# Experts with hidden rows on the partitions: weights streamed tile by tile, no transposes of the activations, GpSimd's loop written out

**Trace summary.** How to read it: one execution, slowest core, us unless ns; L and a number is a source line. 1 busy time by engine, 2 the same in 40 slices (tenths; PEclk the granted TensorE clock), 3 DMA queues, 4 the chain that set the end, 5 groups by cost and what they waited for, 6 DMA issues and landing times. The chain is left out here.

```text
span 2308.2 us, 40333 instructions
## 1 busy us (share of the span) xinstructions
PE 1949.1 (84%) x11494; PEld 957.3 (41%) x11495; DVE 1459.4 (63%) x3201; ACT 1101.6 (48%) x2109; POOL 576.9 (25%) x625
## 2 busy tenths in 40 slices
PE   3698299999999999998499569999779539997785
PEld 3355112333232223222355354554555326665553
DVE  4666488888888788881566674442544537774443
ACT  2233417777677677778233423333333416665333
POOL 1454200000000000000255326666157400000365
PEclk7799659999999999999599789999799759998998
DMA  7011300000000000000011100000411121100013
GB/s 251 24 36 35 99 21 11 11 12 17 18 12 12 12 12 22 11 1 1 25 35 35 51 1 1 1 1 1 148 33 44 50 97 45 52 34 20 17 46 83
DMA packets 64085, 82.88 MB, mean 36 GB/s; under 512 B 10268, under 2 KB 49820, under 8 KB 63388
## 3 DMA queue, kind: packets, MB, share of 16 engines
q1 hardware_dynamic: 51803, 59.06, 7.8%
q0 software_dynamic: 9984, 20.47, 3.3%
q10 hardware_dynamic: 2112, 1.05, 0.2%
HBM read 58.28 MB, written 21.76 MB: 35 GB/s over the span
## 5 line engine op out<-in xcount | busy, mean ns | idle before, releaser
L1358 DVE TENSOR_REDUCE full_part_max<-ps 128x1 f32<-128x512 f32 x1024 | 635.3, 683 | 102.5 <-PE ps L1251 101.2
L1344 ACT ACTIVATE full_p<-ps 128x512 f32<-128x512 f32 x1024 | 538.9, 601 | 268.6 <-PE ps L1264 266.6
L1251 PE MATMUL ps<-full_ks,full_qs 72*128 72x512 bf16 x1024 | 403.7, 402 | 25.4 <-DMA full_ks<-ones_bf 25.4
L1264 PE MATMUL ps<-full_qs,full_ks 75*128 75x512 bf16 x1024 | 385.8, 387 | 9.7 <-issue 5.3
L1277 PE MATMUL ps<-full_p,full_vh 128*32 128x512 f32 x2048 | 276.2, 612 | 0.8 <-ACT full_p L1344 0.7
L1264 PEld LDWEIGHTS ps<-full_qs,full_ks 75*128 75x128 bf16 x1024 | 97.9, 98 | 315.3 <-ACT full_p L1344 236.9
L1251 PEld LDWEIGHTS ps<-full_ks,full_qs 72*128 72x128 bf16 x1024 | 101.0, 99 | 188.9 <-DVE full_part_max L1358 90.9
L1222 POOL COPY full_vh<-xn 128x128 f32 (+1 forms) x16 | 4.6, 293 | 678.9 <-PE ps L1277 678.8
L1358 DVE TENSOR_REDUCE window_top<-ps 128x1 f32<-128x384 f32 (+1 forms) x256 | 130.8, 536 | 68.4 <-PE ps L1242 68.2
L1344 ACT ACTIVATE window_p<-ps 128x384 f32<-128x384 f32 (+1 forms) x256 | 117.9, 480 | 112.2 <-PE ps L1242 107.6
L1749 POOL TENSOR_TENSOR wide_total<-wide_total,wide_p 128x512 f32<-128x512 f32 x112 | 142.9, 1276 | 71.4 <-ACT wide_p L1847 65.0
(11 more groups left out here) (542 smaller groups left out, 3252.8 us busy)
## 6 DMA issues: line engine op xcount, KB each, us to landing
full_qs<-parts_scratch SPq DMA_DIRECT2D x48, 96.0 KB
full_ks<-parts_scratch SPq DMA_DIRECT2D x16, 288.0 KB
window_qs<-parts_scratch SPq DMA_DIRECT2D x48, 96.0 KB
window_ks<-parts_scratch SPq DMA_DIRECT2D x16, 288.0 KB
L_w<-in_L_ffn_W SPq DMA_DIRECT2D x2, 2048.0 KB, 13.7
L_b<-in_L_ffn_b SPq DMA_DIRECT2D x2, 2048.0 KB, 11.7
parts_scratch<-full_in_parts SPq DMA_DIRECT2D x6, 512.0 KB, 5.1
xn_scratch<-xn SPq DMA_DIRECT2D x12, 256.0 KB, 2.3
```

Of the source, the lines that this page charges most:

```text
L1251: last = nc.tensor.matmul(bank, qs[t.s][0:ROWS, qt * P:(qt + 1) * P], ks[t.s][0:ROWS, keys], start=True, stop=not head.MASKED)
L1264: last = nc.tensor.matmul(bank, ks[t.s][:, kt * P:(kt + 1) * P], qs[t.s][:, queries], start=True, stop=not head.MASKED)
L1344: nc.scalar.activation(p[:, ring, p_cols], exp_bank(t, v)[:, 0:queries.stop - queries.start], ACT.Exp, scale=w.scale).then_inc(exp_ready, 1)
L1358: nc.vector.tensor_reduce(to[:, u:u + 1], max_bank(t, u)[:, 0:keys.stop - keys.start], AX.X, ALU.max).then_inc(max_taken, 1)
```

**Old kernel.**

- time before, median of 3 runs: 2311.94 us (2309.21 to 2313.14)
- the profiled execution, its own time: 2310.06 us
- its span in the profile: 2308.2 us
- PE, DVE, ACT, POOL busy: 1949.1, 1459.4, 1101.6, 576.9 us
- DMA: 82.88 MB, mean 36 GB/s
- first to last tile on TensorE: moe0a, moe0b: 79.2 to 216.4 us, 1147.1 to 1284.8 us
- first to last tile on TensorE: moe1a, moe1b: 1687.9 to 1797.7 us, 2169.4 to 2279.2 us
- start of the loads of y: moe0a, moe0b, moe1a, moe1b: 228.6, 1297.4, 1809.6, 2291.1 us

**Computes.**

```python
logits = xt @ Wr + br
pr, idx = jax.lax.top_k(logits, 2)
w = jax.nn.softmax(pr, axis=-1)
cw = jnp.einsum('tk,tke->te', w, jax.nn.one_hot(idx, 8))
for e in range(8):                       # D = 128, DFF = 512, float32
    h = jax.nn.silu(xt @ W1[e] + b1[e]) * (xt @ W2[e] + b2[e])
    y = y + (h @ W3[e] + b3[e]) * cw[:, e:e + 1]
```

**Change tried.** The hidden layer is computed with its rows on the partitions: the up projection's weights are the operand that is loaded, four blocks of 128 hidden rows, and the turned tile of 128 tokens streams through each. The result is what the down projection needs, so the turning of the activations and ScalarE's copy of them are gone. ScalarE copies the turned tile out of PSUM instead of VectorE. The bias is now one number a partition and hidden block, loaded in this form from DRAM, and spread over the 128 tokens by a step of zero. The up projections are no longer kept in SBUF: SyncE asks for those of each tile in a ring of four buffers, by a register with the tile's expert, and TensorE waits for them. The order of the steps in layer 1 is now that of layer 0 (a lag of one tile). GpSimd's loop over the tiles is written out, so it reads its row numbers from the tables themselves, without the copies of four columns. The loads of the attentions' weights go from the first stage to SyncE's queue behind the weights of moe0a's tiles.

```diff
...
             for dst, src in w.transfers:
-                sp.dma_start(dst, src).then_inc(m.weights_loaded, 16)
-            for dst, src in attention_transfers:
-                sp.dma_start(dst, src).then_inc(m.attn_loaded, 16)
+                sp.dma_start(dst, src, allow_slow_non_contiguous=True).then_inc(m.weights_loaded, 16)
...
-def experts(nc, m, name, w, after, out, rotary):
+def experts(nc, m, name, w, after, out, rotary, attention):
...
-    LAG = 1 if gated else 2
+    LAG = 1
...
-        take1 = sb("take1", [P, 2, RING], I32)
-        put1 = sb("put1", [P, 2, RING], I32)
         xsT = sb("xsT", [P, 2, P])
-        h1 = sb("h1", [P, 2, DFF])
-        h2 = sb("h2", [P, 2, DFF])
-        act1 = sb("act1", [P, 2, DFF])
-        aT = sb("aT", [P, 2, DFF])
+        h1 = sb("h1", [P, 2, FC, P])
+        h2 = sb("h2", [P, 2, FC, P]) if gated else None
+        act1 = sb("act1", [P, 2, FC, P])
+        w1 = sb("w1", [P, RING, DFF])
+        w2 = sb("w2", [P, RING, DFF]) if gated else None
         ys = sb("ys", [P, RING, D])
         y_in = [sb(f"y{k}", [P, NT, D]) for k in range(K)]
-        xT_ps, aT_ps, y_ps = m.ps[:, 4, 0:P], m.ps[:, 5, :], m.ps[:, 6, 0:D]
+        xT_ps, y_ps = m.ps[:, 4, 0:P], m.ps[:, 6, 0:D]
         tables = Rotary(nc, m, ctx) if rotary else None
         a = h2 if gated else act1
...
-            def finish_a(t):
-                pe.wait_ge(a_ready, t.j + 1)
-                if not t.is_at(0):
-                    pe.wait_ge(aT_copied, t.j)
-                for f in range(FC):
-                    last = nc.tensor.transpose(aT_ps[:, f * P:(f + 1) * P], a[:, t.s % 2, f * P:(f + 1) * P], m.ident[:])
-                last.then_inc(aT_ready, 1)
-
             def finish_y(t, known):
                 e = expert_of(pe, t, known)
-                pe.wait_ge(aT_copied, t.j + 1)
+                pe.wait_ge(a_ready, t.j + 1)
                 if not t.is_at(0):
                     pe.wait_ge(y_copied, t.j)
                 for f in range(FC):
-                    last = nc.tensor.matmul(y_ps, aT[:, t.s % 2, f * P:(f + 1) * P], w.w3_of(f, e),
-                                            start=(f == 0), stop=(f == FC - 1))
+                    last = nc.tensor.matmul(y_ps, a[:, t.s % 2, f, :], w.w3_of(f, e), start=(f == 0), stop=(f == FC - 1))
                 last.then_inc(y_ready, 1)
 
+            def hidden(t, bank, matrix):
+                for f in range(FC):
+                    last = nc.tensor.matmul(m.ps[:, bank + t.s % 2, f * P:(f + 1) * P], matrix[:, t.s, f * P:(f + 1) * P],
+                                            xsT[:, t.s % 2, :], start=True, stop=True)
+                return last
             def step(t, known):
-                e = expert_of(pe, t, known)
                 pe.wait_ge(xT_copied, t.j + 1)
                 if not t.below(2):
                     pe.wait_ge(h1_biased, t.j - 1)
-                nc.tensor.matmul(m.ps[:, t.s % 2, :], xsT[:, t.s % 2, :], w.w1_of(e), start=True,
-                                 stop=True).then_inc(h1_ready, 1)
+                pe.wait_ge(weights_in[t.s], t.turn * MATRICES * 16)
+                hidden(t, 0, w1).then_inc(h1_ready, 1)
 
                 if not t.below(LAG):
                     expert_of(pe, t.shifted(-LAG), known)
                 if not t.is_at(LAST):
-                    expert_of(pe, t.shifted(1), known)
-                if not gated and not t.is_at(LAST):
-                    transpose_x(t.shifted(1))
-                if not gated and not t.below(LAG):
-                    finish_y(t.shifted(-LAG), known)
-                if not t.is_at(0):
-                    finish_a(t.shifted(-1))
-                if gated and not t.is_at(LAST):
                     transpose_x(t.shifted(1))
                 if gated:
                     if not t.below(2):
                         pe.wait_ge(h2_biased, t.j - 1)
-                    nc.tensor.matmul(m.ps[:, 2 + t.s % 2, :], xsT[:, t.s % 2, :], w.w2_of(e), start=True,
-                                     stop=True).then_inc(h2_ready, 1)
-                if gated and not t.below(LAG):
+                    hidden(t, 2, w2).then_inc(h2_ready, 1)
+                if not t.below(LAG):
                     finish_y(t.shifted(-LAG), known)
 
             transpose_x(Step(0, 0, RING))
             steps(pe, step)
-            if not gated:
-                finish_y(Step(0, LAST - 1, RING), {})
-            finish_a(Step(0, LAST, RING))
             finish_y(Step(0, LAST, RING), {})
...
-            def copy_xT(t):
-                dve.wait_ge(xT_ready, t.j + 1)
-                if not t.below(2):
-                    dve.wait_ge(h2_ready if gated else h1_ready, t.j - 1)
-                nc.vector.tensor_copy(xsT[:, t.s % 2, :], xT_ps).then_inc(xT_copied, 1)
-
-            def add_h_bias(t, e, ps, ready, bias, out, biased, out_used):
+            def add_h_bias(t, e, bank, ready, bias_of, out, biased):
                 dve.wait_ge(ready, t.j + 1)
-                if not t.below(2):
-                    dve.wait_ge(out_used, t.j - 1)
-                nc.vector.tensor_tensor(out[:, t.s % 2, :], ps, bias(e), ALU.add).then_inc(biased, 1)
+                nc.vector.tensor_tensor(out[:, t.s % 2], m.ps[:, bank + t.s % 2, :].rearrange("p (c t) -> p c t", c=FC),
+                                        bias_of(e).unsqueeze(2).to_broadcast([P, FC, P]), ALU.add).then_inc(biased, 1)
...
             def step(t, known):
                 e = expert_of(dve, t, known)
-                add_h_bias(t, e, m.ps[:, t.s % 2, :], h1_ready, w.b1_of, h1, h1_biased, act_done)
-                if not t.is_at(LAST):
-                    copy_xT(t.shifted(1))
+                if not t.below(2):
+                    dve.wait_ge(act_done, t.j - 1)
+                add_h_bias(t, e, 0, h1_ready, w.b1_of, h1, h1_biased)
                 if gated:
-                    add_h_bias(t, e, m.ps[:, 2 + t.s % 2, :], h2_ready, w.b2_of, h2, h2_biased, aT_ready)
-                if gated:
+                    if not t.below(2):
+                        dve.wait_ge(y_ready, t.j - 1)
+                    add_h_bias(t, e, 2, h2_ready, w.b2_of, h2, h2_biased)
                     dve.wait_ge(act_ready, t.j + 1)
                     dve.wait_ge(h2_biased, t.j + 1)
-                    nc.vector.tensor_tensor(h2[:, t.s % 2, :], act1[:, t.s % 2, :], h2[:, t.s % 2, :],
-                                            ALU.mult).then_inc(a_ready, 1)
+                    nc.vector.tensor_tensor(h2[:, t.s % 2], act1[:, t.s % 2], h2[:, t.s % 2], ALU.mult).then_inc(a_ready, 1)
                 if not t.below(LAG):
                     copy_y(t.shifted(-LAG), known)
 
-            copy_xT(Step(0, 0, RING))
...
-            def copy_aT(t):
-                act.wait_ge(aT_ready, t.j + 1)
+            def copy_xT(t):
+                act.wait_ge(xT_ready, t.j + 1)
                 if not t.below(2):
-                    act.wait_ge(y_ready, t.j - 1)
-                nc.scalar.copy(aT[:, t.s % 2, :], aT_ps).then_inc(aT_copied, 1)
+                    act.wait_ge(h2_ready if gated else h1_ready, t.j - 1)
+                nc.scalar.copy(xsT[:, t.s % 2, :], xT_ps).then_inc(xT_copied, 1)
 
             def step(t, _):
-                if not t.is_at(0):
-                    copy_aT(t.shifted(-1))
+                if not t.is_at(LAST):
+                    copy_xT(t.shifted(1))
                 act.wait_ge(h1_biased, t.j + 1)
                 if not t.below(2):
-                    act.wait_ge(a_ready if gated else aT_ready, t.j - 1)
-                nc.scalar.activation(act1[:, t.s % 2, :], h1[:, t.s % 2, :], w.function).then_inc(act_done, 1)
-
+            copy_xT(Step(0, 0, RING))
             steps(act, step)
-            copy_aT(Step(0, LAST, RING))
...
-            def offsets(t, buffer, table, ready):
-
-                half = t.c // RING % 2
-                if t.s == 0:
-                    count = min(RING, SLOT_TILES - t.j) if isinstance(t.j, int) else RING
-                    nc.gpsimd.tensor_copy(buffer[:, half, 0:count], table[:, bass.ds(t.j, count)]).then_inc(ready, 1)
-                    pool.wait_ge(ready, t.turn)
-                return bass.IndirectOffsetOnAxis(buffer[:, half, t.s:t.s + 1], 0)
-
-            def gather(t):
-                if not t.below(RING):
-                    pool.wait_ge(xT_ready, t.j - (RING - 1))
-                rows = offsets(t, take1, m.take, take_ready)
-                nc.gpsimd.nop(nofuse=True)
-                nc.gpsimd.indirect_dma_start(out=xs[:, t.s, :], out_offset=None, in_=m.xn_dram, in_offset=rows
-                                             ).then_inc(gathered[t.s], 16)
-
-            def scatter(t):
-                if t.s == 0 and not t.below(2 * RING):
-                    for r in range(RING):
-                        pool.wait_ge(scattered[r], t.turn * 16 - 32)
-                rows = offsets(t, put1, m.put, put_ready)
-                pool.wait_ge(y_copied, t.j + 1)
```

(130 more changed lines are left out.)

**Outcome.** Faster: a run takes 3.6% less time than it did.

The kernel after takes 2229.43 us (median of 4 runs, 2224.01 to 2231.16), the kernel before, run beside it, 2312.54 us (2309.21 to 2315.44): a ratio of 0.9637 with a 95% interval of 0.9616 to 0.9658, 83 us less. It was forecast faster, at 2252 us.

The account below looks back on a forecast made before the run. The prediction took TensorE to bound layer 0 and GpSimd layer 1; 29 us, 30 us and some 4 us of gain, less up to 3 us for attention loads, made about 60 us, so 2252 us, between 2215 and 2300 us.

Parts of the forecast that it names:

- layer 0's tiles: Layer 0's expert stretches: TensorE would need 3.24 us a tile, 0.37 us less, saving 29 us over 78 tiles.
- the ends of the stretches: After the last tiles of the four expert stretches: shorter ends would save some 4 us.
- late attention loads: First expert stretch: attention loads ahead of the loads of y would cost up to 3 us.
- Layer 1's term: Layer 1's expert stretches: GpSimd without copies would need about 2.5 us a tile, 0.39 us less, saving 30 us.
- the price of TensorE's groups: Layer 0's tiles: each group of four 128-column matmuls takes 0.99 us, three and a 0.27 us transpose 3.24 us.
- The stream of up projections tile by tile: SyncE's queue in the expert stretches: 512 KB or 256 KB more weights a tile, issues should fit into 3.24 us.
- The strongest way to the other side: SyncE needs 4.4 us a layer 0 tile, TensorE waits, layer 1 unchanged: about 2374 us; slower given 0.12.

**Why the time came out at 2229 us, and what the prediction missed.**

The forecast was 2252 us, with 60 us of gain: 29 from layer 0's tiles, 30 from layer 1's, 4 from the ends of the stretches, less 3 for late attention loads. The measured gain is 83 us (ratio 0.9637, 0.9616 to 0.9658). The direction and most of the places were right; sizes and one bound were not. Layer 1's term came out smaller than forecast and the others larger, so that their errors partly cancelled.

**The main cause.** 62.9 of the 80.2 us between the two spans are shorter tiles in the four expert stretches, two in each layer: 40.0 us in layer 0, 22.9 us in layer 1. In layer 0 it is the new layout: TensorE, which paced these tiles almost without a gap, no longer turns the activations. (The copy of the turned tile went from VectorE to ScalarE in the same change; its share was not separated.) With everything of the change but GpSimd's written-out loop, layer 0's two stretches took 243.6 us, against 274.9 before and 234.9 with the whole change; with the written-out loop alone they stayed at 274.9. In layer 1 GpSimd paced the tiles, and neither part brings the gain by itself: the loop written out alone saved 8.7 us (TensorE with its transposes then needs 2.67 us in a tile that was measured), everything but the loop saved nothing (221.1 against 219.4 us), both saved 22.9.

**Layer 0, forecast 29 us, measured 40.0.** The step that failed is the price of TensorE's groups and with it the bound. Groups of four 128-column matmuls were priced 0.99 us from start to start, read from one place in the loop, and the turning of a tile at its busy time, 0.27 us; back to back after the change they take 0.89 and 0.11 us, so TensorE needs 2.79 us a tile, not 3.24. The tiles take 3.12 and 3.06 us on average because VectorE takes 3.0 us in the loop: two bias additions, a wait of 0.28 us for ScalarE, the gate product, the copy of the result y out of PSUM, and 0.55 us of issue, in which it waits for nothing that the profile shows; without the loads of the up projections behind the first four tiles they take 3.02 and 3.03 us. Moving the copy of y into the wait for ScalarE, with no change on TensorE, brought the loop's tile to 2.81 us, layer 0's stretches 11.8 us down and the kernel to 2213.78 us, 15.7 us less. The forecast took TensorE as the bound on both sides; once the transposes were gone the bound had moved. That 3.24 us came near the 3.09 us of the mean tile is luck: 2.79 us, with TensorE still as the bound, would have given some 63 us of gain over the 76 tile periods, an estimate from these rows.

The page "Perfetto Trace Analysis" of the Trainium skill, in its section "Identifying the Most-Contended Engine", says that matmul busy time is no good measure of how close a kernel is to its roofline, because pipelined instructions look smaller in the trace. This case's trace agrees that it is no good measure: TensorE was busy for 111.66 of 118.60 us in the first stretch after, and yet a change of order on VectorE alone shortened the stretch to 112.0 us. But here the pipelined groups look larger: they are shown as 1.06 us and start 0.89 us apart.

**Layer 1, forecast 30 us, measured 22.9.** That GpSimd paces it before and after was right. The term was mis-sized: a gather or scatter was put at 1.25 us without the loop, below the 0.98 + 0.31 us of its own row, but the 0.30 us ahead of each stays, so the pair takes 2.56 us and the tile 2.58 us, where 2.5 was forecast; the 0.30 us saved a tile go with the copies of row numbers.

**The ends, forecast 4 us without a row behind it, measured 11.7.** From the last tile's transpose to the first load of y a stretch took 12.0 to 12.6 us before and 8.2 to 10.4 after. 9.6 of the 11.7 us are there with GpSimd's loop back too (39.2 us against 48.8 over the four), so they belong to the rest of the change: in layer 1, where the lag of the down projection also fell from two tiles to one, 3.2 us a stretch, in layer 0 about 1.6. Which part of the change brings them was not separated.

**The start, up to the first tile, forecast nothing, measured 8.4 us.** This term was missing from the sum. Before, the first stage, which norms the tokens while weights are loaded, ended when SyncE had issued its last load, at 43.7 us, and two issues in it, which otherwise take about 0.45 us, stood for 6.46 and 5.37 us behind the expert weights. With 2 MB of up projections for each of the two matrices and 4 MB of spread biases gone, the router, which follows that stage, starts at 35.56 instead of 44.69 us.

**The attention loads, forecast 3 us lost, measured none.** The forecast had no row for the loss; the first stretch, from its last tile to its loads of y, took 10.3 us with the loads in it and 10.2 us without. With them put back into the first stage the kernel took 2229.09 us in one run and its router started at 35.21 us. Moving them was neither gain nor loss once the weights had left that stage.

**The stream of up projections tile by tile, forecast free, was nearly free.** With its loads cut off behind the first four tiles of a stretch the kernel took 2224.69 us (0.9624, 0.9605 to 0.9644): 4.7 us less, and 5.7 us less in the four stretches' tiles. The strongest way to the other side, SyncE at 4.4 us a tile with 1.5 us an issue, didn't come about; an issue of the stream takes 0.34 us in moe0a's timeline.

What stays open: why a group of matmuls that starts behind a wait of TensorE, as one of the kernel after at 130.39 us behind 0.32 us, is followed 0.99 us later by the next, and one without a wait 0.89 us later; and what fills VectorE's 0.55 us of issue. A register with the tile's expert is loaded there, but that load was not taken away by itself.

**What to carry to other kernels.**

When a change takes work off the engine that sets the pace, list the others' time for one period, gaps and in-order waits included, from the timeline: the two slowest engines were 0.2 us a tile apart here, VectorE at 3.01 and TensorE at 2.79 us in layer 0 after, GpSimd at 2.89 and TensorE at 2.67 us in layer 1 before. Two changes that each lift one of two nearly equal bounds are worth little alone and much together, so try them together before dropping either. In an in-order engine, put work that is ready into the wait for another engine; and look at a stage's last issued transfer, since all engines can be waiting for the queue to take it.

**What the runs showed of the hardware that was not expected.**

- An issue on SyncE's or ScalarE's queue that takes about 0.45 us stood for 6.46 and 5.37 us while some 10 MB asked for earlier were on their way; behind the expert weights without the up projections and the spread biases, each of SyncE's loads of the attentions took 0.43 to 0.44 us.
- Four 128-column float32 matmuls, each with its own loaded operand, take 0.89 us from start to start where nothing holds them up (125.23 to 126.12 us after); one of 512 columns takes the same 0.89 us (138.00 to 138.89 us before).
- A gather or scatter of 128 rows occupies GpSimd for about 0.98 us and keeps some 0.30 us ahead of it, in a loop or written out. The page "Perfetto Trace Analysis" of the Trainium skill, in its section "DMA Instruction — SWDGE (GPSIMD)", says that the reported end of such an instruction is the end of making its descriptors, not of moving the data; the trace of before agrees, with 0.98 us on GpSimd and 2.6 us from issue to landing for moe1a's gathers.
